# Graph network, edge passes one and two: indices given after the old gather, repeats found in one operation per part

### Which function is being tuned?

```python
h = relu(layernorm(x))
# layer one
src_h = h[src] @ W_msg.T + b_msg
msg = src_h + edge_embed[clip(edge_type, 0, 8)]
messages = segment_sum(msg, dst, num_segments=num_nodes)
x = x + gru_cell(messages, h, ...)
h = relu(layernorm(x))
# layer two (self loops added to row and col)
norm = deg_inv_sqrt[row] * deg_inv_sqrt[col]
agg = segment_sum(norm[:, None] * h[row], col, num_segments=N)
out = layernorm(agg @ W.T + b) * gamma + beta
x = x + out
# layer three, for which pass two prepares coefficients and marks of repeated sources
msg = einsum('ebd,bdf->ef', comps[edge_type][:, :, None] * h[col][:, None, :], bases)
out = segment_sum(msg * alpha[edge_type] * norm[:, None], row, num_segments=n)
```

### What does the change do?

ACT gives a group's indices ten groups ahead, not eight. In the narrow form of the loop, which runs on this data (`w is None`), it waits for the old gather of the slot to have landed, and not for the PE. Pool waits, besides the indices, for the PE to have multiplied the slot's old rows. In pass two three VectorE operations on 128x512 (compare, mask, reduce) become four on 128x128, which compare with the column's source numbers, multiply by the mask and add up in one; `dv` then counts one per group. The same two edits of indices and gathers are made in pass one.

```diff
@@ gather (both passes)
                 pool.wait_ge(idx_ready, r * GB + s + 1)
+                pool.wait_ge(multiplied, r * GB + s + 1)
                 pool.nop(nofuse=True)
@@ give_indices (both passes)
-                act.wait_ge(multiplied, r * GB + s + 1)
+                if w is not None:
+                    act.wait_ge(multiplied, r * GB + s + 1)
+                elif not isinstance(r, int) or r > 0:
+                    act.wait_ge(gathered[s % R], r * (16 * J))
                 act.activation(slot[:, s % R, :], t["src_i"][:, ds((i * GB + s) * J, J)], ACT.Copy).then_inc(idx_ready, 1)
...
-            with_nodes(act, S, t, [(R, give_indices), (0, store_coefficients)],
+            with_nodes(act, S, t, [(R + 2, give_indices), (0, store_coefficients)],
@@ find_repeats (pass two)
-                link = Link(v, dv, n * 3 + 3)
                 v.wait_ge(spread, n + 3)
                 v.wait_ge(coeffed, n + 1)
                 v.tensor_scalar(type_hot[:, s % 2, :], ps_type[0:T50, :], t["pcol"][0:T50, 0:1], None, ALU.is_equal).then_inc(hot, 1)
-                link(v.tensor_tensor(same[:, :, :], ps_src[:, :].rearrange("p (e j) -> p j e", j=J),
-                                     bcast(src_f[:, ds(g * J, J)], 2, P), ALU.is_equal))
-                link(v.tensor_tensor(same_b[:, :, :], same[:, :, :], bcast(before[:, :], 1, J), ALU.mult))
-                link(v.tensor_reduce(dup[:, ds(g * J, J)], same_b[:, :, :], AX_X, ALU.add), False)
+                for j in range(J):
+                    find = v.scalar_tensor_tensor(same[:, j, :], ps_src[:, :].rearrange("p (e j) -> p j e", j=J)[:, j, :],
+                                                  src_f[:, ds(g * J + j, 1)], before[:, :], ALU.is_equal, ALU.mult,
+                                                  accum_out=dup[:, ds(g * J + j, 1)])
+                find.then_inc(dv, 1)
@@ spread_ids (pass two, PE)
-                pe.wait_ge(dv, n * 3 + 3)
+                pe.wait_ge(dv, n + 1)
```

More of the change, by code:

```diff
@@ L758, in normed @@
                     act.activation(h1[:, k, :], x1[:, k, :], ACT.Relu, bias=mean[:, k:k + 1], scale=var[:, k:k + 1]).then_inc(acted, 1)
-            with_nodes(act, S, t, [(R, give_indices)],
+            with_nodes(act, S, t, [(R + 2, give_indices)],
                        [(0, stage_sums), (1, copy_turned), (2, copy_message), (6, sigmoids), (8, tanhs), (11, roots), (13, normed)])
@@ L921, in sum_gcn_phase @@
         type_hot, coef = sb("type_hot", [T50, 2, GE], BF16), sb("coef", [3 * BASES, 2, GE], BF16)
-        same, same_b = sb("same", [P, J, P]), sb("same_b", [P, J, P])
+        same = sb("same", [P, J, P])
         ps_sum = [ps(f"sum{k}") for k in range(2)]
@@ L1071, in _ @@
             v.wait_ge(consts, 2)
-            v.sem_inc(dv, 3)
+            v.sem_inc(dv, 1)
             v.sem_inc(node_dv, C)
@@ L1140, in _ @@
                        [(1, add_own), (3, scale), (5, norm), (6, spread_second), (8, scales)],
-                       after=lambda turns: v.wait_ge(dv, turns * (3 * GB) + 3))
+                       after=lambda turns: v.wait_ge(dv, turns * GB + 1))
             assert prepare.n == PREP - 3
@@ L1149, in _ @@
         def _(pe):
-            pe.wait_ge(dv, 3)
+            pe.wait_ge(dv, 1)
             pe.sem_inc(spread, 2)
```

### What did one profiled run look like?

The page is one execution under the profiler, slowest core; times in us unless marked ns, Lnnn a source line. Parts: engine busy times, 40 slices in busy tenths (PEclk is TensorE's granted clock), DMA queues, the critical chain, the costliest instruction groups (busy, mean ns, idle before and its releaser), DMA issues. The chain is left out here.

```text
span 10366.1 us, 155890 instructions
## 1 busy us (share of the span) xinstructions
PE 7781.4 (75%) x36696; PEld 5846.5 (56%) x36696; DVE 5129.0 (49%) x12311; ACT 1901.3 (18%) x5050; POOL 7001.0 (68%) x6298
## 2 busy tenths in 40 slices
PE   0577777776888888888888888888214888888841
PEld 0466666663444444467777777777113666666631
DVE  3455554556787887732222222222423555555556
ACT  1011111111222222222222222222011111111110
POOL 0677777775777777778888888888303777777700
PEclk6555555555555555577777777777555555555555
DMA  3422222222222222244444444444432333233311
GB/s 113 158 65 65 66 67 66 65 65 62 77 78 79 77 80 77 78 66 56 56 56 56 56 56 56 56 56 56 105 95 62 83 82 82 82 82 82 82 44 36
DMA packets 827588, 745.40 MB, mean 72 GB/s; under 512 B 136613, under 2 KB 722957, under 8 KB 827516
## 3 DMA queue, kind: packets, MB, share of 16 engines
q0 software_dynamic: 376576, 415.18, 22.0%
q1 hardware_dynamic: 388028, 278.79, 8.8%
q10 hardware_dynamic: 62912, 50.63, 1.5%
HBM read 518.76 MB, written 225.30 MB: 72 GB/s over the span
## 5 line engine op out<-in xcount | busy, mean ns | idle before, releaser
L1425 POOL DMA_INDIRECT scat<-msg_out,msg_idx x1568 | 2418.8, 1543 | 492.6 <-issue 403.6
L1973 POOL DMA_INDIRECT soft_x<-proj,soft_slot x1568 | 1479.9, 944 | 1036.2 <-ACT soft_slot L1994 595.2
L713 POOL DMA_INDIRECT L_rows<-H,L_slot x1568 | 1581.9, 1009 | 760.4 <-issue 441.9
L973 POOL DMA_INDIRECT L_rows<-H,L_slot x1568 | 1505.2, 960 | 496.8 <-issue 477.3
L1517 PE MATMUL msg_ps_msg<-msg_hb,msg_lhs 128*128 128x128 f32 x6272 | 1600.4, 436 | 0.5 <-DVE msg_lhs L1490 0.5
L1517 PEld LDWEIGHTS msg_ps_msg<-msg_hb,msg_lhs 128*128 128x128 f32 x6272 | 1493.0, 328 | 188.4 <-issue 187.6
L1490 DVE SCALAR_TENSOR_TENSOR msg_lhs<-msg_dst_sp,msg_node,msg_ps_c 128x512 f32<-128x512 f32 x784 | 551.0, 744 | 2049.1 <-ACT msg_dst_sp L1445 2047.4
L852 PE MATMUL L_sum<-L_onehot,L_rows 128*128 128x64 f32 x3136 | 698.2, 397 | 516.5 <-DMA L_rows<-H,L_slot 511.7
L852 PEld LDWEIGHTS L_sum<-L_onehot,L_rows 128*128 128x128 f32 x3136 | 635.8, 301 | 601.9 <-issue 420.9
L1177 PEld LDWEIGHTS L_sum<-L_onehot,L_rows 128*128 128x128 f32 x3136 | 698.1, 328 | 367.7 <-issue 361.1
L1177 PE MATMUL L_sum<-L_onehot,L_rows 128*128 128x64 f32 x3136 | 764.4, 426 | 186.2 <-DMA L_rows<-H,L_slot 184.0
(11 more groups left out here) (366 smaller groups left out, 11284.2 us busy)
## 6 DMA issues: line engine op xcount, KB each, us to landing
L_rows<-H,L_slot POOLq DMA_INDIRECT x3136, 2.5
msg_hb<-HB SPq DMA_DIRECT2D x392, 128.0 KB
soft_at_in<-in_edge_attr_dram SPq DMA_DIRECT2D x391, 128.0 KB
scat<-L_zeros SPq DMA_DIRECT2D x64, 408.0 KB
rel_parts<-scat SPq DMA_DIRECT2D x200, 128.0 KB, 2.6
HB<-L_prod ACTq DMA_DIRECT2D x49, 512.0 KB, 2.9
scat<-msg_out,msg_idx POOLq DMA_INDIRECT x1568, 3.3
soft_x<-proj,soft_slot POOLq DMA_INDIRECT x1568
```

The source lines that it names most:

```text
L713: pool.indirect_dma_start(rows[:, k, j, :], None, t["H0"], bass.IndirectOffsetOnAxis(ap=slot[:, k, j:j + 1], axis=0)).then_inc(gathered[k] ...
L973: pool.indirect_dma_start(rows[:, k, j, :], None, t["H1"], bass.IndirectOffsetOnAxis(ap=slot[:, k, j:j + 1], axis=0)).then_inc(gathered[k] ...
L1425: pool.indirect_dma_start(t["scat"][j], bass.IndirectOffsetOnAxis(ap=idx[:, k, j:j + 1], axis=0), out[:, k, j, :], None, compute_op=ALU.ad ...
L1973: pool.indirect_dma_start(x[:, s, j, :], None, t["proj"], bass.IndirectOffsetOnAxis(ap=slot[:, s, j:j + 1], axis=0)).then_inc(gathered[s % ...
```

### What were the times without the change?

| | |
|---|---|
| median time | 10386.47 us |
| profiled execution: time, span | 10367.83 us, 10366.1 us |
| Pool busy over the span | 7001.0 us (68%) |
| PE busy; VectorE (DVE) busy | 7781.4 us (75%); 5129.0 us (49%) |
| gathers of pass one (L713, Pool), 1568 | 1581.9 us busy, mean 1009 ns |
| gathers of pass two (L973, Pool), 1568 | 1505.2 us busy, mean 960 ns |
| PE idle for gathered rows, pass one (L852) | 511.7 us |
| PE idle for gathered rows, pass two (L1177) | 184.0 us |

### What did the forecast say?

The prediction took Pool's issue of gathers to bound both edge passes. From 10386.5 us it took 2 us for the hop and 4 us for shorter gathers, and added 2 us at the ends: 10382 us, range 10352 to 10404.

### What happened to the run time?

Change in run time: +0.1%.

The changed kernel took 10398.28 us (median of 40 runs, 10391.7 to 10401.94), the kernel before 10388.25 us (median of 40, 10380.47 to 10398.13): a ratio of 1.001, 95% interval 1.0005 to 1.0015. It is slower by some 10 us, 0.1%.

The account below looks back on a forecast made before the run.

Parts of the forecast that it names:

- forecast of no change, a little faster: Whole kernel: 10382 us predicted from 10386.5 us; within 0.2% had chance 0.65, faster by over 0.2% had 0.20.
- Both passes are bound by Pool: Both edge passes: Pool issues 1568 gathers in each, idle 0.30 us before every gather as an issue gap.
- The hop from the PE over ACT to Pool: Start of both passes: hidden already except once at each start, where shortening it gains about 1 us each.
- VectorE's saving in pass two: Pass two: three operations over 512 columns become four over 128, saving 0.8 us a group, 330 us in all, off the path.
- Shorter gathers: Pass two: gather mean 960 ns against median 944, so at most 25 us to gain; 4 us counted.
- ACT, and the PE behind it, run some two groups later: Both passes: coefficients, node work and PE run some two groups (10 us) later; 2 us counted at the ends.
- the ring: Eight slots for gathered rows: almost drained, a slot long free when Pool returns, so there is room for the lag.
- the last ten steps: End of a pass: these steps no longer wait, one reason only 2 us was counted at the ends.
- The way to the slower side: Pass ends: lag not made up, or ring filled where node work bunches, about 10407 us; slower by over 0.2%, 0.15.
- within 0.2%: Whole kernel: the case of a time within 0.2% of the kernel before, given chance 0.65.

### Why the forecast of no change, a little faster, came out a little slower

The measured outcome, 10398.3 us for 10388.3 us, is the difference of two effects of unlike sign. Both act on the length of Pool's indirect gathers, and Pool bounds both passes.

**The main cause is that ACT gives pass one's indices ten groups ahead and not eight: it costs some 27 to 32 us.** With the lead, ACT's wait and Pool's wait of pass one all put back, the changed kernel took 10371.6 us and Pool's gathers there 1589.6 us for 1618.1 us; with only the lead cut from ten groups to eight it took 10369.8 us and 1584.6 us. (Between the medians 10398.3 and 10371.6 lie 27 us. The kernel before took 10388.25 us beside the one and 10392.95 us beside the other; by the ratios to it, 1.001 and 0.9979, it is 0.31% or 32 us.) A gather that starts while VectorE runs an operation that reads two tensors of SBUF is, but for a start in the operation's last moments, held until that operation has ended. The lead shifts VectorE's work against the gathers, and more of them are held for longer: of the gathers of pass one that started in the comparison of 128x512 that makes the "lo" one-hot matrix, 44 before and 129 after were held through it and the comparison behind it, which made 27.6 and 75.6 us over the 944 ns of a gather that starts in none. That this is the mechanism was shown by giving the one-hot operations one operand from PSUM: the mean gather of pass one fell from 1032 to 948 ns and the time to 10268.3 us. With that edit in the kernel before as well (10292.2 us), the gathers of pass one differed by 4.7 us between the two kernels (1486.1 and 1481.4 us), where the profiles without it differ by 36.2 us.

**Against it, pass two gains some 11 to 21 us by the new VectorE operation.** Put alone into the kernel before, it brought 10365.3 us for 10386.2 us; taken out of the changed kernel, it left 10409.2 us, and pass two's gathers rose from 1492.7 to 1508.6 us. What it takes away is the mask operation with two SBUF tensors: in three profiles with it 153 to 172 gathers started in it, at means of 1059 to 1166 ns. The size is less sure than the sign: in the run with the new operation alone the gathers of pass two took 1503.2 us, only 2.0 us less than in the profile of the kernel before, whose profiled execution was a short one.

The Trainium skill, in "SBUF — State Buffer", section "Who interferes with whom", says that a VectorE instruction with two SBUF inputs contends with a GpSimd instruction that reads SBUF, because its second input comes through the read interface the two share. The traces of the two kernels agree, for gathers whose indices lie in SBUF: means of 943 to 944 ns where the gather starts in no such operation or in one that reads PSUM, and of 999 to 1403 ns where it starts in a one-hot or mask operation with two SBUF tensors.

Point by point, as the prediction put it:

- *Both passes are bound by Pool, which waits for nobody.* Right. Every gather is preceded by 0.30 us before and after, and the length of each pass is the sum of its gathers and those gaps.
- *The hop from the PE over ACT to Pool was hidden, and shortening it gains about 1 us at the start of each pass.* It was hidden: Pool never waited for it. The gain is too small to be told from the spread: the first gather came at 293.4 us for 293.9 us, but at 293.3 us in the run with the new VectorE operation alone, which has the old hop; from the last gather start of pass one to the first of pass two it was 56.4 us for 58.4 us, and 56.9 and 59.1 us in two other runs with the old hop.
- *VectorE's saving in pass two is 0.8 us a group and off the path.* The size was nearly right (the stretch went from 2.2 to 1.16 us a group, so 1.05 us), and no run shows that this busy time by itself bought anything. It was priced by its length only; what counted was which of the operations had both inputs in SBUF.
- *Shorter gathers could bring 25 us in pass two at most; 4 us were counted.* Mis-sized. The bound came from one profiled execution whose pass two had 25 us of excess over 944 ns a gather; the same pass two had 49 us in another profile (of the kernel before, its pass one's one-hot operations given one operand from PSUM). Timed, the new operation gave 11 us (taken out of the changed kernel) to 21 us (alone). The cause of the excess wasn't looked for.
- *ACT, and the PE behind it, run some two groups later, and that costs about 2 us because the ring has room and the last ten steps don't wait.* This is the step that failed: the lead was priced at 2 us, and in pass one it cost 27 to 32 us. The lag is real (pass two's additions 10.1 to 10.6 us behind their gathers) and is made up at the end of each pass, where the last additions are again 4.0 to 5.1 us behind. But in pass one the lag isn't even: 5.2 us in some steps and up to 9.0 in others. The sum took the lengths of pass one's gathers as given, a term put at nothing, though their mean of 1009 ns stood 65 ns above the median, which makes 101.7 us over the pass. That excess grew to 137.9 us in the profiled execution, since gathers that fall under VectorE's one-hot operations are held.
- *The way to the slower side would be a lag not made up, or a full ring.* Neither happened; behind the first gather of each pass Pool never waited beyond its 0.30 us. The slower side came by a way that the prediction didn't have.

The range held the time, 10398.3 in 10352 to 10404, and within 0.2% was the likeliest case; the direction was wrong, 4 us forecast one way and 10 us measured the other. That the range held is in part luck: the cost of 27 to 32 us was not foreseen, and the gain of 11 to 21 us that was under-counted hid a third of it or more.

What stays open: whether the earlier indices are worth anything in pass two. With them and the new operation (pass one as before) the ratio was 0.9979, with the new operation alone 0.9981. The gathers of pass two took 1490.0 and 1503.2 us in the two profiles, and as two profiles of the old form differ by 24 us, that difference isn't settled. Nor is it shown why the lag in pass one differs from step to step (that ACT's node work lies in some steps only is an argument), nor what decides whether a gather held by the lo one-hot gets through behind it or is held on by the next operation.

### What carries over to other kernels?

Where Pool's indirect gathers bound a pass, look at their mean against their median, and at what VectorE runs when the long ones start. A VectorE operation with both inputs in SBUF can cost such a gather most of its length (533 ns for one of 0.68 us), and more where the next one follows on it, though VectorE here was busy for under half of the span; moving a constant operand to PSUM took 130 us out of the changed kernel, more than ten times the change's net effect. And a change of who waits for whom, even one off the critical path, shifts phases, so its cost has to be read from the bounding engine's own durations, not only from its waits.

### What did the runs show of the hardware?

- A gather is held by an operation that was running when it started, not by one that began behind it. In pass one of the kernel before, the first one-hot operation began 0.02 to 0.10 us after the start of 53 gathers, with none running at that start, and they took 944 ns in the mean and 947 at most; in the changed kernel it began over 0.1 us after the start of 119 gathers, with a mean of 944 ns and a maximum of 952. A held gather ended 0.81 to 0.82 us after the end of the operation that held it (1540.76 for 1539.95 us, 1543.01 for 1542.19 us), and one that was already held could be held on by the next operation, for 1.95 us in all.
- VectorE can be the one that waits, but only for a moment. In the changed kernel's pass one 49 target one-hots (the comparison of 128x256 at L524) that started 13 to 42 ns ahead of a gather took 469 to 498 ns for a median of 424, and ended 0.45 to 0.46 us after the gather's start; those gathers were not held (940 to 947 ns). The five with a lead of 47 to 58 ns took 426 ns and held their gathers for some 0.25 us. With one operand from PSUM no target one-hot took over 423 ns. A meeting in which VectorE waited:

```profile
513.73 0.50 DVE L524 TENSOR_TENSOR L_onehot<-dst_rel,iota 128x256 f32<-128x256 f32 x1
513.77 0.94 POOL L714 DMA_INDIRECT L_rows<-H,L_slot  x1 [0.30 <-issue]
```

- The Trainium skill, in the same section of "SBUF — State Buffer", says that whoever issues first has the shared pair for its whole instruction. It says so of VectorE's two-port modes, which no run here isolates. For two SBUF tensors against a gather the traces show either side waiting, but the gather made VectorE wait for 45 to 74 ns only, not for its whole 944 ns.
- The new operation with its sum costs two instructions on VectorE, 335 ns and 74 ns in the median, but four of them with their reads take 1.16 us, because they overlap.
